# One VectorE instruction for causal mask and row minimum in both attentions of a two-layer decoder

## The diff under test

In both attentions two `tensor_tensor_reduce` instructions, over 128 and 256 columns, add the mask to the scores in PSUM, write the sum back and give the minimum of each row. VectorE's separate mask add of the first attention and TensorE's mask matmul of the second are gone. The mask tile is widened from 128 to 256 columns, the second half zeros.

```diff
@@ scores(n), TensorE @@
-                    m = pe.matmul(ps[:, P:3 * P], QT[:, par, h, P:T], KT[:, par, j, :], start=False, stop=not gated,
+                    m = pe.matmul(ps[:, P:3 * P], QT[:, par, h, P:T], KT[:, par, j, :], start=False, stop=True,
                                   skip_group_check=True)
-                    if gated:
-                        m = pe.matmul(ps[:, 0:2 * P], identb[:, :], bcast(maskb[:, :], 2), start=False, stop=True,
-                                      skip_group_check=True)
                     m.then_inc(scored, 1)
@@ maxima(n), VectorE @@
-                    if not gated:
-                        diagonal = ps[:, 0:2 * P].rearrange("p (i s) -> p i s", i=TPB)
-                        v = vown.up(dve.tensor_tensor(diagonal, diagonal, bcast(maskb[:, :], TPB), ALU.add))
-                        dve.wait_ge(vown.sem, v)
-                    dve.tensor_reduce(nmx[:, n % 4, 0:1], ps[:, 0:P], AX, ALU.min)
-                    dve.tensor_reduce(nmx[:, n % 4, 1:2], ps[:, P:3 * P], AX, ALU.min).then_inc(max_ready, 1)
+                    for i, (c0, c1) in enumerate(((0, P), (P, 3 * P))):
+                        m = dve.tensor_tensor_reduce(ps[:, c0:c1], ps[:, c0:c1], maskb[:, 0:c1 - c0], 1.0, 3e38, ALU.add,
+                                                     ALU.min, nmx[:, n % 4, i:i + 1])
+                    m.then_inc(max_ready, 1)
@@ tiles and constants @@
-        cm.maskb = sb("maskb", [P, P], BF16)
+        cm.maskb = sb("maskb", [P, 2 * P], BF16)
-         "c_maskb": np.triu(np.full((P, P), MASKED, np.float32), 1).astype(bf)}
+         "c_maskb": np.hstack([np.triu(np.full((P, P), MASKED, np.float32), 1), np.zeros((P, P))]).astype(bf)}
```

## What the kernel has to compute

```
scores = einsum('bhqd,bhkd->bhqk', q, k) * scale
scores = where(tril(ones(256, 256)), scores, -inf)
attn   = softmax(scores, axis=-1)
out    = einsum('bhqk,bhkd->bhqd', attn, v)
```

## Where the time went without the edit

| | before |
|---|---|
| time, median of 3 (lowest to highest) | 1165.59 us (1159.96 to 1167.67) |
| the profiled execution's own time | 1167.82 us |
| its span | 1166.0 us |
| busy share TensorE / VectorE / ScalarE / GpSimd | 90% / 61% / 45% / 43% |
| mean granted TensorE clock | 0.955 |

### Profiler output for the unedited kernel

How to read it: one execution, slowest core, us unless ns; L and a number is a source line. 1 busy time by engine, 2 the same in 40 slices (tenths; PEclk the granted TensorE clock), 3 DMA queues, 4 the chain that set the end, 5 groups by cost and what they waited for, 6 DMA issues and landing times. The chain is left out here.

```text
span 1166.0 us, 16764 instructions
## 1 busy us (share of the span) xinstructions
PE 1054.8 (90%) x5404; PEld 821.6 (70%) x5404; DVE 708.3 (61%) x1575; ACT 528.2 (45%) x1372; POOL 503.7 (43%) x588
## 2 busy tenths in 40 slices
PE   7789999999799997898999996868998998988995
PEld 3468888888554443676777774657886887877784
DVE  2587585845468873576787556755267267284434
ACT  3235555556357663222222333564464464554324
POOL 1445343534211001246777773759178177194000
PEclk9999999999869997999999998989999999999998
DMA  7000000000300000566332102000000002000001
GB/s 249 1 1 1 2 1 1 1 1 2 102 2 1 2 1 18 144 206 179 95 103 65 55 19 73 1 1 1 1 1 2 1 1 109 1 3 1 1 1 37
DMA packets 37455, 43.24 MB, mean 37 GB/s; under 512 B 20373, under 2 KB 31574, under 8 KB 36728
## 3 DMA queue, kind: packets, MB, share of 16 engines
q1 hardware_dynamic: 37368, 42.16, 12.2%
HBM read 40.98 MB, written 1.18 MB: 36 GB/s over the span
## 5 line engine op out<-in xcount | busy, mean ns | idle before, releaser
L709 POOL TENSOR_SCALAR L_prob<-L_prob,L_rinv 128x128 f32<-128x128 f32 (+1 forms) x256 | 109.5, 441 | 180.7 <-DVE L_rinv L604 179.7
L462 ACT ACTIVATE L_prob<-psum,L_nmx 128x128 f32<-128x128 f32 (+1 forms) x256 | 105.0, 419 | 33.2 <-DVE L_nmx L600 33.0
L278 PE MATMUL psum<-w_hi,L_xh 128*128 128x512 f32 x192 | 90.5, 471 | 19.1 <-DVE L_xl L527 11.9
L1105 ACT ACTIVATE M_silu<-psum 128x512 f32<-128x512 f32 x52 | 31.1, 598 | 161.7 <-PE psum L1076 161.7
L1124 POOL TENSOR_TENSOR M_silu_w<-M_silu,M_spread 128x512 f32<-128x512 f32 x48 | 65.5, 1365 | 69.8 <-issue 31.2
L704 POOL TENSOR_TENSOR L_q_rot<-L_t_cos,L_t_sin 128x512 f32<-128x512 f32 x40 | 51.2, 1279 | 97.8 <-DVEq L576 97.8
L502 ACT ACTIVATE L_probT<-psum 128x384 f32<-128x384 f32 x128 | 62.4, 488 | 53.5 <-PE psum L340 51.3
L940 ACT ACTIVATE X_probT<-psum 128x512 f32<-128x512 f32 x128 | 68.0, 603 | 38.9 <-PE psum L903 38.5
L954 DVE TENSOR_REDUCE X_mx<-psum 128x4 f32<-128x1024 f32 x64 | 75.9, 1218 | 12.8 <-PE psum L899 12.7
L350 PE MATMUL psum<-L_probT,L_V 128*128 128x256 f32 x256 | 78.2, 388 | 2.6 <-DVE L_outT L662 2.6
L278 PE MATMUL psum<-w_lo,L_xh 128*128 128x512 f32 x192 | 78.7, 410 | 0.0
(11 more groups left out here) (317 smaller groups left out, 2887.6 us busy)
## 6 DMA issues: line engine op xcount, KB each, us to landing
M_spread<-comb_rows SPq DMA_DIRECT2D x16, 384.0 KB, 3.8
wA<-in_L_attn_w_qkv SPq DMA_DIRECT2D x4, 1280.0 KB, 12.0
M_spread<-comb_rows SPq DMA_DIRECT2D x16, 256.0 KB, 5.4
raw_g<-in_L_ffn_wg SPq DMA_DIRECT2D x16, 192.0 KB, 3.4
raw_u<-in_L_ffn_wu SPq DMA_DIRECT2D x16, 192.0 KB, 3.7
raw_d<-in_L_ffn_wd SPq DMA_DIRECT2D x8, 384.0 KB, 5.5
ffn_raw<-in_L_ffn_W SPq DMA_DIRECT2D x3, 1024.0 KB, 7.6
wA<-in_L_attn_Wq SPq DMA_DIRECT2D x4, 512.0 KB, 8.2
```

Of the source, the lines that this page charges most:

```text
L278: m = pe.matmul(b_proj[u % 2][:, :], x[:, kc, i * P:(i + 1) * P], ww, start=(kc == 0 and z == 0), stop=(kc == KC - 1 and z == 2))
L462: m = act.activation(prob[:, n % NPROB, c0:c1], b_score[n % 2][:, c0:c1], ACT.Exp, bias=nmx[:, n % 4, i:i + 1], scale=-1.0, accum_out=rsum ...
L709: m = pool.tensor_scalar(prob[:, n % NPROB, c0:c1], prob[:, n % NPROB, c0:c1], rinv[:, n % 4, i:i + 1], 1.0, ALU.mult, ALU.mult)
```

## On the chip

Run time stayed within half a per cent, down by 0.46%.

| | before | after |
|---|---|---|
| median of 14 runs each (lowest to highest) | 1163.24 us (1158.55 to 1167.92) | 1158.24 us (1151.80 to 1165.98) |
| the profiled execution's own time | 1167.82 us | 1161.82 us |
| its span | 1166.0 us | 1160.0 us |

The ratio after to before is 0.9954, 95% interval 0.9933 to 0.9975: 5.0 us between the medians, within 1% as forecast. Ratios and intervals are estimated from the fast runs alone (one run of the kernel before, in the last two experiments, was slow), so a ratio can differ a little from that of the two medians.

A forecast was written before the change was run, and what follows sets the result against it. TensorE was taken to bound both attentions where the change acts. From 1165.6 us, 5 us was taken off for the second attention and 1 us for the first, giving about 1160 us, range 1149 to 1172.

The forecast's parts named there:

- slight gain from TensorE's mask matmul in the second attention: Second attention, 64 heads: TensorE loses the mask matmul, 7.4 us on the bounding engine, of which 5 us was booked.
- almost nothing from VectorE in the first: First attention, 64 heads: 26 us of VectorE work goes, off the path that sets the end; 0 to 2 us booked.
- slack for VectorE's added work in the second: Second attention: VectorE's added work, up to 20 us in all, fits in its 105 us of slack.
- VectorE's saving of 0.4 us a head: First attention: mask and minima go from 1.14 us to an estimated 0.73 us a head on VectorE.
- The slot of the mask matmul: Second attention: 256 columns hold TensorE about 0.115 us, read from neighbours, 7.4 us over 64 heads.
- The waiting: Second attention: part of TensorE's 7.4 us comes back as waiting, since it already idles 10% there; 5 us stays booked.
- the saving: Second attention: TensorE saves 7.4 us over 64 heads without the mask matmul, before waiting.
- VectorE's price: Second attention: from 0.70 to about 0.73 us a head, or 0.3 us more with separate accumulator reads of 0.15 us each.
- The rival: Second attention: VectorE's queue delays rope work and projection banks, TensorE waits 20 us; about 1178 us; slower by over 1%: 0.13.

The follow-up runs named there:

- the last two experiments: Kernel before with the second attention's mask matmul twice a head, 1166.18 us; changed kernel with two extra minima a head there, 1161.65 us; both against 1162.67 us.

## Looking back

### Why the prediction was right, and which of its terms were off

The forecast was 1160 us, 5.6 us below the time before, with a slight gain from TensorE's mask matmul in the second attention, almost nothing from VectorE in the first, and slack for VectorE's added work in the second. Measured were 5.0 us between medians of 1163.24 and 1158.24 us, ratio 0.9954 (0.9933 to 0.9975). The main cause of the gain is that TensorE, which runs its instructions in order and is busy for 292.9 of the 317.3 us of the second attention's heads, no longer issues 64 mask matmuls there. That the total agrees to 0.6 us is partly luck, as the interval allows a gain of 2.9 to 7.8 us.

- **The second attention carries the gain.** With the change there alone the kernel took 1157.14 us against 1161.31 us (0.9962, 0.9934 to 0.9989). With only the matmul taken out, the mask left out and VectorE as before, it took 1156.18 us (0.9957, 0.9939 to 0.9975). From first score matmul to last output matmul the four profiled kernels without the matmul take 310.5 to 313.2 us and the two with one a head 317.3 and 318.4 us, 6.1 us apart in the mean.
- **The first attention gives nothing that can be timed.** The prediction booked 0 to 2 us, as TensorE has at most 2.5 us of idle time in the 172 us that it looked at. With the change there alone the ratio was 1.0018 (0.9995 to 1.0041), and the heads took 230.9 us instead of 231.4 us in the traces of before and after. VectorE's saving of 0.4 us a head came as estimated by the starts (1.01 to 0.60 us; its busy time fell by 21.7 us, where 26 us were booked), and none of it was on the path. Part of that agreement is luck: the prediction added up durations that overlap, 1.14 us for 1.01 before and 0.73 us for 0.60 after, and the two errors cancelled.
- **The slot of the mask matmul was right.** Estimated at 0.115 us from its neighbours, not at its 273 ns duration; from none to five a head the distance between the instructions around it grew from 0.67 to 1.21 us, so 0.11 us each, 7.0 us over 64 heads.
- **The waiting held, the saving was booked too small.** The prediction let TensorE save 7.4 us and wait 2.4 us more. Between the traces of before and after its busy time in those heads fell by 8.9 us and its idle time rose by 4.2 us. Over all six traces (busy 292.9 and 291.6 us with one matmul a head; 284.0, 282.4, 283.2 and 283.9 us without) the busy time falls by 8.9 us in the mean and the idle time rises by 2.8 us, from 25.6 to 28.4 us. The term that the prediction has at nothing is the clock: TensorE was busy for 20.8 us at the lower of its two levels (granted 0.50) before and for 14.6 us after. At half speed the 6.2 us fewer are an estimate of 3.1 us of the 8.9 us, which leaves 5.8 us, somewhat under the 7.0 us of slots. Whether the missing matmul brought that about or chance isn't settled: the same figure is 17.2 us with the change in the first attention alone and 11.3 to 14.0 us in the other three kernels without the matmul. In the trace of before, a stop of TensorE of 2.35 us near 981 us was followed by the lower clock; after the change, one of 2.46 us near 978 us was not.
- **VectorE's price was misjudged in a harmless direction.** For the second attention the prediction feared up to 0.3 us a head more, for a separate read of each accumulator (and left these reads out in the first attention). Such reads are there, 256 of 141 ns, but they start together with the next instruction: a head occupies VectorE 0.06 us more by the starts (0.53 to 0.59 us, not the 0.70 to 0.73 us of the prediction's durations). The wider pass took 465 ns, not the 432 ns of the plain addition.
- **The rival did not occur.** It was 1178 us, if the fused instruction takes more than twice the plain one and a delayed VectorE queue makes TensorE wait 0.3 us a head. The fused instruction took nowhere near that. And with two more minima a head put ahead of it in the second attention, 27 us more of VectorE's busy time, the heads took 313.2 us against 312.6 us with the change, so even a longer queue would have cost TensorE little.

The total alone could not have carried these readings. Between the first attention's last output matmul and the start of the second attention's heads, in code that no kernel here touches, the traces differ by up to 9 us, more than the effect. Windows over the changed stage saw it through.

### What to carry to other kernels

Where one in-order engine is nearly full, price an instruction taken from it by the distance between the starts of its neighbours times the count (here 0.11 us times 64), and expect that its waits for other engines give some of that back and that its clock may add or take some. Work taken from the engines beside it is worth little until that engine waits for them: 22 us less of VectorE gave nothing here that could be timed. When the effect is near the scatter between runs, time the changed stage by its own first and last instruction, and don't take the price of removing work from what adding it costs.

### What the runs showed of the hardware

- Added TensorE work was mostly paid by waits and by the clock: 256 more matmuls of 128x256 in the second attention's heads, 28 us of slots, made that stage 6.5 us longer. The clock rose from 0.98 or less to 1.00 in all its stretches but the first, TensorE's busy time at the lower level fell from 20.8 to 3.2 us, and its idle time fell from 24.4 to 14.1 us.
- A VectorE instruction that adds and reduces in one pass on PSUM took 297 ns for 128 and 465 ns for 256 columns, beside 432 ns for the plain 256-column addition and 289 and 414 ns for the plain minima. Its accumulator read of 141 ns starts together with the next instruction, so that two passes with their reads occupied VectorE for 0.60 us.
- The untouched middle of the kernel varied with the clock. Here it is in the kernel with only the mask matmul taken out, and in the one with the change in the second attention only:

```profile
305.00:700.30 395.30, 359.17 (x1848) 248.98 (x1847) 275.25 (x583) 156.34 (x301) 167.72 (x139) 0.93 0.27 73
```

```profile
305.00:709.20 404.20, 365.65 (x1847) 254.49 (x1845) 275.37 (x583) 156.86 (x301) 166.22 (x139) 0.91 0.26 71
```

  The same work took 395.3 us at a mean granted clock of 0.93 and 404.2 us at 0.91.
